# A recommendation kernel: its top tower cut by tiles of 128, with fewer gathers a step, L1 in two parts and four z buffers at the end

## Chip, cores and metric

One core of a Trainium2 chip. The metric is the device time of one launch in microseconds (us), the median over the runs.

## What is computed

A batch of 1024 rows looks up 32 embedding tables of 16 dimensions (float32). Three CIN layers follow, each for every dimension on its own, then a small tower:

```
x0 = e                                             # 1024 x 32 x 16
for W in (W0, W1, W2):
    xk = relu(einsum('bmd,bhd,mhk->bkd', x0, xk, W))   # 64 outputs a layer
    outs.append(sum(xk, axis=2))                       # sum over the 16 dims
h = concat(outs, dense_ctx)                        # 208 columns
h = relu(h @ W_top1 + b_top1)                      # 512
h = relu(h @ W_top2 + b_top2)                      # 256
y = h @ W_top3                                     # 1
```

## The kernel before

The batch is cut into 8 tiles of 128 rows, the 16 dimensions into 4 groups of 4; a tile and a group make a pair t (0 to 31), whose arrays have 512 columns. The program is a pipeline of steps p = 0 to 36, one pair a step, and each engine has its own hand-written order of the steps. In step p:

- DVE (L747 and `products`, L722) multiplies for CIN layer 2 of pair p-3 and layer 3 of pair p-5: four groups g of four row blocks each, so eight products of 128x2048 a full step (L732), alternating between the two layers. In steps 35 and 36 only layer 3 is left, four products each. Each layer has two z buffers, g % 2. So a product waits until PE has used the one before the last (`z_used`).
- PE (`step`, L885) runs for g = 0 to 3: a part of layer 1 of pair p-2 (`layer1`, L832), in some steps the `turn` of a tile (four transposes, L876), in some steps a tower unit (`tower`, L800), and then the 16 matmul halves of group g (`both_layers`, L853, or `one_layer`, L865, where just one layer is left). Layer 1 has five row blocks; up to step 7 they go as one block at g = 2, from step 8 as parts of two, two and one at g = 0, 1 and 2.
- POOL (L483) makes the layer-1 products of pair p-1 (L496), adds up the relu outputs over dimensions (`dim_sum`, L446; the last gives `zsum`), and then issues gathers of table rows for later tiles (`gather`, L431). `GATHERS` says how many after which pair: 8, but 12 after pair 3 and 9 after pairs 7 to 10. The 192 gathers of tiles 2 to 7 go in one sequence.
- ACT (L586) first evacuates a tower unit of the step before (`tower_out`, L565), then in steps 4i sorts the gathered rows of tile i (`sort_rows`, L514) and copies the turned lines out (`copy_lines`, L522), evacuates layer 1 (`relu`, L537) and spreads relu outputs into the `xk` operand of the next layer's products (`spread`, L550: half u = 0 is one of two activations, half u = 1 one of four), squares (L530), and last the relus of layers 2 and 3.
- SP stores the turned lines as a "wheel" in HBM and loads `x4` and `xb` from it ahead of time.

The turn and the tower share one PSUM bank, `turned`; each waits until ACT has copied the last content out (`lines_ready`, `part_ready`). The turn of tile i is in step 4i (of tile 1 in step 5), at g = 2.

The tower runs in units laid out by `tower_schedule` (L76). A key (p, g) says before which group of PE it stands. Before the change three parts of 256 columns (two tiles each) have eight units: four of layer 1, one for each 128 outputs (two matmuls of 256 columns), and four of layer 2, each half of the four k of one output block (two matmuls of 256). They stand at g = 3 of steps 14 to 33; the last part's four layer-2 units stand in step 34, at g = 0 to 3. Tile 6 is one unit of eight matmuls of 128 columns in step 35 and one in step 36, at g = 1. Tile 7 comes after the last step with its own code (L970 to L985), after `y` of the first seven tiles (L963).

Of the kernel before, what the change touches and what calls it, by code (L numbers as in the profile page):

```python
# [39 lines left out]
SUMS = 5  # L40
BATCH, FIELDS, DIM, HID = 1024, 32, 16, 64
P128 = 128
# [28 lines left out]

PART = 2 * P128
PARTS = [(0, PART), (PART, PART), (2 * PART, PART), (3 * PART, P128)]


def tower_schedule():  # L76

    plan = {}
    for c in range(3):
        first = 8 * c + 14  # L80
        for m in range(M1):
            plan[first + m, 3] = (1, c, m, 0, 2)
        if c < 2:
            for i in range(2 * M2):
                plan[first + M1 + i, 3] = (2, c, i // 2, 2 * (i % 2), 2)
        else:
            for i in range(2 * M2):
                plan[first + M1, i] = (2, c, i // 2, 2 * (i % 2), 2)
    plan[PAIRS + 3, 1] = (1, 3, None, 0, 2)
    plan[PAIRS + 4, 1] = (2, 3, None, 0, M1)  # L90
# [30 lines left out]
def build_program(nc, dense_t, ids, ids_picked, packs, tables, w0_fwd, w0_bwd, w1_cin, w2_cin,  # L121
                  w_top1, b_top1, w_top2, b_top2, w_top3, y_out):
    ctx = ExitStack()
    with ctx:
# [21 lines left out]
        z = sb("z", [P128, 2, 2, GROUP, COLS])  # L146
        h1 = sb("h1", [P128, M1, PART])
        h2 = sb("h2", [P128, M2, BATCH])
# [57 lines left out]
        h2_last = [xk[1][:, 1, 0:P128], acc1[:, 0:P128]]  # L206
        y_early = [acc[1][0:1, 0:2 * PART], acc[1][QUAD:QUAD + 1, 0:PART + P128]]
        y_last = acc[0][0:1, 0:P128]
# [60 lines left out]
        def parts_ended(p, g):  # L269

            return sum(1 for at, (layer, c, m, k0, ks) in TOWER.items()
                       if at < (p, g) and (layer == 1 or k0 + ks == M1))

# [239 lines left out]
        def _(act):  # L513
# [51 lines left out]
            def tower_out(p, g):  # L565

                layer, c, m, k0, ks = TOWER[p, g]
                if layer == 2 and k0 + ks < M1:
                    return
                first, width = PARTS[c]  # L570
                act.wait_ge(part_done, parts_ended(p, g) + 1)
                if layer == 1 and c == 0 and m == 0:
                    act.wait_ge(tower_loaded, 16 * 7)
                for i in range(M1 if layer == 1 else M2) if m is None else [m]:
                    at = width * (i if m is None else i % 2)
                    if layer == 1:
                        last = nc.scalar.activation(h1[:, i, 0:width], turned[:, at:at + width], ACT.Relu,  # L577
                                                    bias=bt1_sb[:, i:i + 1])
                    else:
                        last = nc.scalar.activation(h2[:, i, first:first + width], turned[:, at:at + width], ACT.Relu,  # L580
                                                    bias=bt2_sb[:, i:i + 1])
                last.then_inc(part_ready, 1)
# [71 lines left out]
            for m in range(M1):  # L654
                act.wait_ge(h1_done, m + 1)
                nc.scalar.activation(h1[:, m, 0:P128], h1_last[m], ACT.Relu, bias=bt1_sb[:, m:m + 1]).then_inc(h1_ready, 1)
            for m in range(M2):
# [8 lines left out]
        def _(dve):  # L666
# [55 lines left out]
            def products(n, t, g):  # L722
# [68 lines left out]
            dve.wait_ge(y_done, 2)  # L791
            nc.vector.tensor_copy(y_sb[:, 0:2 * PART], y_early[0]).then_inc(y_ready, 1)
            nc.vector.tensor_copy(y_sb[:, 2 * PART:BATCH - P128], y_early[1]).then_inc(y_ready, 1)


        @block.tensor
        def _(pe):
            pe.wait_ge(ident_ready, 1)

            def tower(p, g):  # L800

                layer, c, m, k0, ks = TOWER[p, g]
                first, width = PARTS[c]
                cols = slice(first, first + width)
                if layer == 1 and not m:
                    for n in range(2):
                        pe.wait_ge(summed[n], SUMS * (first + width) // P128)
                    if c == 0:
                        pe.wait_ge(tower_loaded, 16 * 7)
                same_step = sum(1 for at in range(g) if (p, at) in TOWER and at % 2 == 1)  # L810
                wait(pe, part_ready, parts_ended(p, g) - same_step)
                wait(pe, lines_ready, min(p // PPT, TILES - 1) + 1)
                for i in range(M1 if layer == 1 else M2) if m is None else [m]:
                    out = turned[:, width * (i if m is None else i % 2):][:, 0:width]
                    ms = slice(P128 * i, P128 * (i + 1))
                    for k in range(k0, k0 + ks):
                        if layer == 2:
                            last = nc.tensor.matmul(out, wt2_sb[:, k, ms], h1[:, k, 0:width], start=k == 0,  # L818
                                                    stop=k == M1 - 1)
                        else:  # L820
                            rows_k = P128 if k == 0 else HID + DIM
                            last = nc.tensor.matmul(out, wt1_sb[0:rows_k, k, ms], zsum[k][0:rows_k, cols],  # L822
                                                    start=k == 0, stop=k == 1)
                if layer == 1 or k0 + ks == M1:
                    last.then_inc(part_done, 1)

# [38 lines left out]
            def one_layer(n, t, bank, g):  # L865

                pe.wait_ge(z_ready[n], GROUPS * t + g + 1)
                for v in range(GROUP):
                    k = GROUP * g + v
                    for c in range(2):  # L870
                        last = nc.tensor.matmul(acc[bank][HID * c:HID * (c + 1), 0:CHUNK], weights[n][:, k, :],  # L871
                                                z[:, n, g % 2, v, CHUNK * c:CHUNK * (c + 1)],
                                                start=k == 0, stop=k == 2 * MT - 1)
# [11 lines left out]
            def step(tile, j):  # L885
# [74 lines left out]
            wait(pe, r_ready[2], PAIRS - 1)  # L960
            for n, (out, cols) in enumerate(zip(y_early, (slice(0, 2 * PART), slice(2 * PART, BATCH - P128)))):
                for k in range(M2):
# [13 lines left out]
            for k in range(M1):  # L976
                pe.wait_ge(h1_ready, k + 1)
                for m in range(M2):
                    last = nc.tensor.matmul(h2_last[m], wt2_sb[:, k, P128 * m:P128 * (m + 1)], h1[:, k, 0:P128],
                                            start=k == 0, stop=k == M1 - 1)  # L980
# [69 lines left out]
```

## Time and profile before

| what | value |
|---|---|
| median of 3 runs (lowest to highest) | 634.67 us (633.84 to 635.31) |
| the profiled execution's own time | 632.85 us |
| its span, first to last instruction | 631.0 us |
| PE, DVE, ACT, POOL busy | 597.0, 590.6, 335.0, 438.3 us |
| granted TensorE clock, mean | 1.000 |

The profile is of one execution. PE is TensorE's matmuls, PEld its weight loads (they overlap PE), DVE VectorE, ACT ScalarE, POOL GpSimd; L732 is line 732 of the kernel. In a timeline "x2" counts instructions merged into one piece; a float32 matmul has two records on PE, so a unit of two matmuls is x4. "[1.59 <-POOL z L496]" is the idle time before the piece and what ended it. The ends of matmuls are modelled, and a piece overlaps the next by up to 0.1 us; the chain of waits shows the net times.

### The profile page before, as it was taken

How to read it: one execution, taken by the hardware profiler on the slowest of the kernel's cores; microseconds unless marked ns; L12 is line 12 of the kernel's file. 1: busy time of each engine (PE TensorE's matmuls, PEld its weight loads, DVE VectorE, ACT ScalarE, POOL GpSimd, SP SyncE). 2: the span in 40 equal slices, each digit the busy share in tenths (PEclk: the TensorE clock that was granted, in tenths of full speed). 3: DMA queues.
4: the chain of work that ended last, by engine and by line, in shares of the span. 5: the costliest groups of instructions: out<-in, count | busy, mean ns of one | idle time of the engine just before them, and what ended most of it. 6: DMA issues, size and time to landing. Idle time of an engine off the chain costs nothing.

```text
span 631.0 us, 8822 instructions
## 1 busy us (share of the span) xinstructions
PE 597.0 (95%) x3210; PEld 255.0 (40%) x3210; DVE 590.6 (94%) x293; ACT 335.0 (53%) x599; POOL 438.3 (69%) x351
## 2 busy tenths in 40 slices
PE   7888988899999899999999999999999999998988
PEld 6755333333333334333333333333333333333355
DVE  5689999899999999999999999999999999999874
ACT  0345544566545456665555556666555555666242
POOL 7777888888888878888888888887883355320020
DMA  8587593248433644348433744347432724300000
GB/s 297 133 288 249 149 323 123 102 105 288 148 107 93 223 140 156 136 107 279 138 113 91 237 139 155 136 116 271 152 113 73 253 111 151 133 1 1 1 2 1
DMA packets 49054, 92.01 MB, mean 146 GB/s; under 512 B 12865, under 2 KB 35857, under 8 KB 40818
## 3 DMA queue, kind: packets, MB, share of 16 engines
q1 hardware_dynamic: 39554, 88.61, 41.4%
q0 software_dynamic: 7584, 1.96, 2.7%
q10 hardware_dynamic: 1872, 0.88, 0.6%
q8 instruction: 26, 0.43, 0.3%
q14 instruction: 18, 0.15, 0.1%
HBM read 81.70 MB, written 9.70 MB: 145 GB/s over the span
## 4 chain that ended last, share of the span: by engine, by line
PE 63%; POOL 16%; DMA 5%; issue 5%; DVE 5%; SPq 3%; ACT 1%; ACTq 0%; POOLq 0%; DVEq 0%
PE acc_l L860 47%; PE acc_l L845 8%; POOL rows L441 8%; POOL z L496 6%; DVE z L732 3%; PE turned L818 2%; DMA wheel<-lines 2%; PE turned L822 2%; POOL zacc L456 2%; SPq L322 2%; DMA x<-wheel 2%; PE acc_l L871 1%; DMA xb<-pack 1%; DVE rows L706 1%; SPq L366 1%
## 5 line engine op out<-in xcount | busy, mean ns | idle before, releaser
L732 DVE TENSOR_TENSOR z<-xb,xk 128x2048 f32<-128x2048 f32 x256 | 565.0, 2279 | 21.5 <-PE acc_l L860 12.4
L860 PE MATMUL acc_l<-z,w_sb 128*64 128x512 f32 x1920 | 435.6, 595 | 9.5 <-DVE z L732 8.3
L441 POOL DMA_INDIRECT rows<-tbl,ids_sb x224 | 216.1, 965 | 68.5 <-issue 66.8
L860 PEld LDWEIGHTS acc_l<-z,w_sb 128*64 128x64 f32 x1920 | 140.5, 137 | 244.6 <-issue 240.4
L496 POOL TENSOR_TENSOR z<-x,xb 128x2048 f32<-128x2048 f32 x29 | 132.5, 4569 | 43.2 <-DMA xb<-wheel 42.8
L561 ACT ACTIVATE xk<-r 32x512 f32<-32x512 f32 x256 | 151.6, 592 | 18.7 <-DVE z L732 14.9
L543 ACT ACTIVATE r<-acc_l 64x256 f32<-64x256 f32 x72 | 27.2, 377 | 184.0 <-PE acc_l L845 177.9
L845 PE MATMUL acc_l<-z,w_sb 128*64 128x256 f32 (+1 forms) x640 | 86.5, 384 | 9.2 <-POOL z L496 5.2
L557 ACT ACTIVATE xk<-r 64x512 f32<-64x512 f32 x128 | 76.2, 596 | 6.0 <-DVE z L732 3.5
L845 PEld LDWEIGHTS acc_l<-z,w_sb 128*64 128x64 f32 (+1 forms) x640 | 44.5, 135 | 74.8 <-issue 61.5
L456 POOL TENSOR_TENSOR zacc<-zacc,r 128x512 f32<-128x512 f32 (+1 forms) x31 | 39.6, 1279 | 42.2 <-ACT r L547 33.8
L547 ACT ACTIVATE r<-acc_l 64x512 f32<-64x512 f32 x60 | 35.5, 591 | 4.1 <-PE acc_l L860 2.6
L871 PE MATMUL acc_l<-z,w_sb 128*64 128x256 f32 x256 | 30.7, 384 | 3.3 <-DVE z L732 3.3
L456 POOL TENSOR_TENSOR zacc<-r 128x512 f32<-128x512 f32 (+1 forms) x16 | 20.4, 1274 | 15.7 <-ACT r L547 15.7
L871 PEld LDWEIGHTS acc_l<-z,w_sb 128*64 128x64 f32 x256 | 17.6, 136 | 15.5 <-DVE z L732 6.9
L527 ACT ACTIVATE lines<-turned 128x512 f32<-128x512 f32 x8 | 4.8, 597 | 34.3 <-PE turned L882 34.3
L518 ACT ACTIVATE rows_t<-rows 128x512 f32<-128x512 f32 x8 | 5.0, 626 | 33.2 <-DVE rows L706 20.2
L534 ACT ACTIVATE z<-x 32x512 f32<-32x512 f32 x32 | 20.1, 630 | 4.7 <-DMA x<-wheel 4.0
L830 PE MATMUL acc_l<-ident 128*128 128x128 f32 x132 | 17.5, 297 | 1.7 <-POOL ident L473 1.7
L830 PEld LDWEIGHTS acc_l<-ident 128*128 128x128 f32 x132 | 17.0, 211 | 2.6 <-POOL ident L473 1.7
L818 PE MATMUL turned<-h,wt_sb 128*128 128x256 f32 (+1 forms) x64 | 15.6, 374 | 2.0 <-ACT h L577 2.0
L478 POOL DMA_INDIRECT rows<-tbl,ids_sb x13 | 13.2, 1013 | 4.7 <-issue 3.7
(67 smaller groups left out, 140.4 us busy)
## 6 DMA issues: line engine op xcount, KB each, us to landing
xb<-wheel SPq DMA_DIRECT2D x63, 1024.0 KB, 5.0
x<-wheel SPq DMA_DIRECT2D x124, 64.0 KB
rows<-tbl,ids_sb POOLq DMA_INDIRECT x237
wheel<-lines SPq DMA_DIRECT2D x12, 160.0 KB
wheel<-lines SPq DMA_DIRECT2D x7, 256.0 KB
wheel<-lines SPq DMA_DIRECT2D x7, 192.0 KB
wheel<-lines SPq DMA_DIRECT2D x6, 224.0 KB
xb<-pack SPq DMA_DIRECT2D x1, 1152.0 KB, 10.1
```

What stands on the lines that cost most here:

```text
L441: pool.indirect_dma_start(out=rows[:, tile % 2, n, :], out_offset=None, in_=tables[n], in_offset=bass.IndirectOffsetOnAxis(ap=ids_sb[:, n: ...
L456: pool.tensor_tensor(zacc[n][:, :], first, out[:, jj, :], ALU.add).then_inc(summed[n], 1)
L496: pool.tensor_tensor(z1[:, slot, 0:L1_FULL, :], x4[:, slot, :].unsqueeze(1).broadcast_to([P128, L1_FULL, COLS]), xb[:, s, 0:L1_FULL, :], A ...
L547: last = nc.scalar.activation(r[n][:, jj, :], sums[side:side + HID, :], ACT.Relu)
L557: last = nc.scalar.activation(xk[n][QUAD * q:QUAD * (q + 2), 0, :], r[n][:, jj, :], ACT.Copy)
L561: last = nc.scalar.activation(xk[n][QUAD * q:QUAD * (q + 1), 1, :], r[n][k0:k0 + QUAD, jj, :], ACT.Copy)
L732: nc.vector.tensor_tensor(z[:, n, g % 2, :, :], xb[:, s, v0:v0 + GROUP, :], xk[n][:, u, :].unsqueeze(1).broadcast_to([P128, GROUP, COLS]), ...
L818: last = nc.tensor.matmul(out, wt2_sb[:, k, ms], h1[:, k, 0:width], start=k == 0, stop=k == M1 - 1)
L830: nc.tensor.matmul(bank[:, 0:P128], ident[:, :], ident[:, :], start=True, stop=True)
L845: last = nc.tensor.matmul(acc1[HID * c:HID * (c + 1), 0:CHUNK], w0_sb[0:rows_k, k, :], z1[0:rows_k, slot, k, CHUNK * c:CHUNK * (c + 1)], s ...
L860: last = nc.tensor.matmul(acc[bank][HID * n:HID * (n + 1), :], weights[n][:, k, :], z[:, n, g % 2, v, :], start=k == 0, stop=k == 2 * MT - 1)
L871: last = nc.tensor.matmul(acc[bank][HID * c:HID * (c + 1), 0:CHUNK], weights[n][:, k, :], z[:, n, g % 2, v, CHUNK * c:CHUNK * (c + 1)], st ...
```

## The change

Five things. (1) The tower goes by tiles of 128 rows: each tile 0 to 5 has four units at g = 3 of steps 4i + 10 to 4i + 13, two of layer 1 with two output blocks each and two of layer 2 with one output block and all four k; each unit is four matmuls of 128 columns. Tile 6 has its four units at (34, 1), (34, 3), (35, 2) and (36, 1). (2) On ACT the unit of (34, 1) is evacuated between the two spreads of step 34. (3) Pairs 7 to 10 lose their ninth gather; the sequence ends a step later. (4) Layer 1 on PE stands in two parts (two blocks at g = 1, three at g = 2) in steps 5 and 7 to 11; steps up to 4 and step 6 keep the one block at g = 2, and steps from 12 the three parts. (5) For the last two pairs, groups 2 and 3 of layer 3 use the z buffers of layer 2, so layer 3 has four. `h1` shrinks from 256 to 128 columns; the early y is cut at 512 as before.

```diff
-PARTS = [(0, PART), (PART, PART), (2 * PART, PART), (3 * PART, P128)]
 def tower_schedule():
     plan = {}
...
+    for tile in range(TILES - 1):
+        first = PPT * tile + 10
+        units = [(1, tile, (0, 1)), (1, tile, (2, 3)), (2, tile, (0,)), (2, tile, (1,))]
+        if tile < TILES - 2:
+            places = [(first + i, 3) for i in range(4)]
         else:
+            places = [(PAIRS + 2, 1), (PAIRS + 2, 3), (PAIRS + 3, 2), (PAIRS + 4, 1)]
+        plan.update(zip(places, units))
     return plan
-GATHERS = {DVE_PAIRS: TPC + 4} | {t: TPC + 1 for t in range(2 * PPT - 1, 3 * PPT - 1)}
+GATHERS = {DVE_PAIRS: TPC + 4}
...
+        def l1_parts(p):
+            if p <= PPT or p == PPT + 2:
+                return {2: range(L1_TILES)}
+            if p < 3 * PPT:
+                return {1: range(2), 2: range(2, L1_TILES)}
+            return {g: range(2 * g, min(2 * g + 2, L1_TILES)) for g in range(GROUPS - 1)}
+
+        def z_side(n, t, g):
+            return 0 if n == 1 and t >= PAIRS - 2 and g > 1 else n
...
 ACT, tower_out and step:
+                for i, m in enumerate(ms):
+                    out, bias = ((h1[:, m, :], bt1_sb) if layer == 1 else (h2[:, m, bass.ts(tile, P128)], bt2_sb))
+                    last = nc.scalar.activation(out, turned[:, bass.ts(i, P128)], ACT.Relu, bias=bias[:, m:m + 1])
...
-                for g in range(GROUPS):
-                    if (p - 1, g) in TOWER and p - 1 < PAIRS + 3:
-                        tower_out(p - 1, g)
+                if p <= PAIRS + 2 and (p - 1, 3) in TOWER:
+                    tower_out(p - 1, 3)
...
                 if in_range(t2):
                     spread(1, t2, j, 0)
+                if p == PAIRS + 2:
+                    tower_out(p, 1)
...
                 if in_range(p - 1):
                     squares(p - 1)
-                if p >= PAIRS + 3 and (p, 1) in TOWER:
-                    tower_out(p, 1)
+                if p >= PAIRS + 2:
+                    for g in range(2, GROUPS) if p == PAIRS + 2 else range(GROUPS):
+                        if (p, g) in TOWER:
+                            tower_out(p, g)
 DVE, products:
-                wait(dve, z_used[n], GROUPS * t + g - 1)
-                nc.vector.tensor_tensor(z[:, n, g % 2, :, :], xb[:, s, v0:v0 + GROUP, :],
+                if t < PAIRS - 2 or n == 0:
+                    wait(dve, z_used[n], GROUPS * t + g - 1)
+                elif t == PAIRS - 2:
+                    if g < 2:
+                        dve.wait_ge(z_used[1], GROUPS * t + g - 1)
+                    else:
+                        dve.wait_ge(z_used[0], GROUPS * PAIRS)
+                else:
+                    dve.wait_ge(z_used[1], GROUPS * (t - 1) + g + 1)
+                nc.vector.tensor_tensor(z[:, z_side(n, t, g), g % 2, :, :], xb[:, s, v0:v0 + GROUP, :],
 PE, tower and step:
+                for i, m in enumerate(ms):
+                    for k in range(2 if layer == 1 else M1):
...
+                        last = nc.tensor.matmul(turned[:, bass.ts(i, P128)], weight, data, start=k == 0,
+                                                stop=k == (2 if layer == 1 else M1) - 1)
...
-                    if p < 2 * PPT:
-                        if g == 2:
-                            layer1(p - 2, j % 2)
-                    elif g < GROUPS - 1 and in_range(p - 2):
-                        layer1(p - 2, j % 2, range(2 * g, min(2 * g + 2, L1_TILES)))
+                    if g in l1_parts(p) and in_range(p - 2):
+                        layer1(p - 2, j % 2, l1_parts(p)[g])
```

## Rows read from the trace of the kernel before

**Rows 1.** The page, engines' busy time and the chain's share by engine.
```profile
PE 597.0 (95%) x3210; PEld 255.0 (40%) x3210; DVE 590.6 (94%) x293; ACT 335.0 (53%) x599; POOL 438.3 (69%) x351
...
PE 63%; POOL 16%; DMA 5%; issue 5%; DVE 5%; SPq 3%; ACT 1%; ACTq 0%; POOLq 0%; DVEq 0%
```

**Rows 2.** Windows of one step (us; busy us by engine; clock; DMA).
```profile
258.80:276.77 17.97, 17.97 (x93) 6.82 (x93) 17.97 (x9) 10.70 (x20) 15.51 (x14) 1.00 0.31 90
...
294.20:311.78 17.58, 17.47 (x89) 6.64 (x89) 17.58 (x9) 10.33 (x19) 14.99 (x14) 1.00 0.46 150
```

**Rows 3.** Timeline of DVE, steps 9 to 15 (start, us, what, count, idle before).
```profile
133.91 44.04 DVE L732 TENSOR_TENSOR z<-xb,xk 128x2048 f32<-128x2048 f32 x20 [1.39 <-PE acc_l L860]
178.33 35.25 DVE L732 TENSOR_TENSOR z<-xb,xk 128x2048 f32<-128x2048 f32 x16 [0.38 <-PE acc_l L860]
214.78 35.25 DVE L732 TENSOR_TENSOR z<-xb,xk 128x2048 f32<-128x2048 f32 x16 [1.20 <-PE acc_l L860]
250.40 11.08 DVE L732 TENSOR_TENSOR z<-xb,xk 128x2048 f32<-128x2048 f32 x5 [0.36 <-PE acc_l L860]
```

**Rows 4.** Timeline of DVE from the last full steps to the end.
```profile
559.20 26.45 DVE L732 TENSOR_TENSOR z<-xb,xk 128x2048 f32<-128x2048 f32 x12
...
601.59 4.49 DVE L732 TENSOR_TENSOR z<-xb,xk 128x2048 f32<-128x2048 f32 x2 [2.29 <-PE acc_l L860]
...
618.31 2.29 DVE L732 TENSOR_TENSOR z<-xb,xk 128x2048 f32<-128x2048 f32 x1 [1.51 <-PE acc_l L871]
```

**Rows 5.** Timeline of ACT, the sorts of tiles 2 and 3.
```profile
128.85 0.63 ACT L518 ACTIVATE rows_t<-rows 128x512 f32<-128x512 f32 x1 [9.15 <-DMA rows<-tbl,ids_sb]
...
196.81 0.63 ACT L518 ACTIVATE rows_t<-rows 128x512 f32<-128x512 f32 x1 [3.65 <-DMA rows<-tbl,ids_sb]
```

**Rows 6.** Timeline of PE, steps 6 to 13.
```profile
88.48 2.50 PE L845 MATMUL acc_l<-z,w_sb 128*64 128x256 f32 x20
...
129.54 0.66 PE L882 MATMUL turned<-ident,rows_t 128*128 128x128 f32 x4 [1.10 <-ACT rows_t L518]
...
200.32 0.66 PE L882 MATMUL turned<-ident,rows_t 128*128 128x128 f32 x4
...
210.19 1.08 PE L845 MATMUL acc_l<-z,w_sb 128*64 128x256 f32 x8 [1.59 <-POOL z L496]
```

**Rows 7.** Timeline of POOL, a gather, the products of pairs 16 and 20.
```profile
126.51 0.94 POOL L441 DMA_INDIRECT rows<-tbl,ids_sb  x1 [0.30 <-issue]
...
290.66 4.58 POOL L496 TENSOR_TENSOR z<-x,xb 128x2048 f32<-128x2048 f32 x1
...
358.74 4.57 POOL L496 TENSOR_TENSOR z<-x,xb 128x2048 f32<-128x2048 f32 x1
```

**Rows 8.** Chain of waits in the tail (start, us, what).
```profile
584.00 3.58 PE acc_l L860 x16
587.59 1.06 PE turned L818 x4
...
605.90 1.90 PE acc_l L871 x16
...
614.40 1.98 PE turned L818 x16
...
622.60 1.81 PE acc_l L963 x7
```

**Rows 9.** Groups by line and shape, weight loads of the tower's second layer.
```profile
L818 PEld LDWEIGHTS turned<-h,wt_sb 128*128 128x128 f32 x64 | 10.0, 189 | 12.8 <-issue 12.2
```

**Rows 10.** Timeline of PE, two tower units of the tail.
```profile
582.90 1.10 PE L818 MATMUL turned<-h,wt_sb 128*128 128x256 f32 x4 [1.99 <-ACT h L577]
...
603.88 0.46 PE L822 MATMUL turned<-zsum,wt_sb 128*128 128x128 f32 x2 [0.63 <-ACT h L580]
```

**Rows 11.** Timeline of ACT, steps 34 and 35.
```profile
596.84 2.40 ACT L561 ACTIVATE xk<-r 32x512 f32<-32x512 f32 x4 [9.90 <-DVE z L732]
601.55 1.21 ACT L547 ACTIVATE r<-acc_l 64x512 f32<-64x512 f32 x2 [2.31 <-PE acc_l L860]
```

More of the change, by code:

```diff
@@ L146, in build_program @@
         z = sb("z", [P128, 2, 2, GROUP, COLS])
-        h1 = sb("h1", [P128, M1, PART])
+        h1 = sb("h1", [P128, M1, P128])
         h2 = sb("h2", [P128, M2, BATCH])
@@ L269, in parts_ended @@
         def parts_ended(p, g):
-            return sum(1 for at, (layer, c, m, k0, ks) in TOWER.items()
-                       if at < (p, g) and (layer == 1 or k0 + ks == M1))
+            return sum(1 for at in TOWER if at < (p, g))
+        def l1_parts(p):
[6 more added lines that the diff above has]
+            return 0 if n == 1 and t >= PAIRS - 2 and g > 1 else n
         def steps(step, first=0):
@@ L565, in tower_out @@
             def tower_out(p, g):
[L567 to L570, printed above, removed]
+                layer, tile, ms = TOWER[p, g]
                 act.wait_ge(part_done, parts_ended(p, g) + 1)
-                if layer == 1 and c == 0 and m == 0:
+                if layer == 1 and tile == 0:
                     act.wait_ge(tower_loaded, 16 * 7)
[L574 to L581, printed above, removed]
+                for i, m in enumerate(ms):
+                    out, bias = ((h1[:, m, :], bt1_sb) if layer == 1 else (h2[:, m, bass.ts(tile, P128)], bt2_sb))
+                    last = nc.scalar.activation(out, turned[:, bass.ts(i, P128)], ACT.Relu, bias=bias[:, m:m + 1])
                 last.then_inc(part_ready, 1)
@@ L655, in _ @@
                 act.wait_ge(h1_done, m + 1)
-                nc.scalar.activation(h1[:, m, 0:P128], h1_last[m], ACT.Relu, bias=bt1_sb[:, m:m + 1]).then_inc(h1_ready, 1)
+                nc.scalar.activation(h1[:, m, :], h1_last[m], ACT.Relu, bias=bt1_sb[:, m:m + 1]).then_inc(h1_ready, 1)
             for m in range(M2):
@@ L791, in _ @@
             dve.wait_ge(y_done, 2)
[L792 to L793 removed]
+            nc.vector.tensor_copy(y_sb[:, 0:COLS], y_early[0]).then_inc(y_ready, 1)
+            nc.vector.tensor_copy(y_sb[:, COLS:BATCH - P128], y_early[1]).then_inc(y_ready, 1)
         @block.tensor
@@ L800, in tower @@
             def tower(p, g):
[L802 to L805, printed above, removed]
+                layer, tile, ms = TOWER[p, g]
+                cols = bass.ts(tile, P128)
+                if layer == 1 and ms[0] == 0:
                     for n in range(2):
-                        pe.wait_ge(summed[n], SUMS * (first + width) // P128)
-                    if c == 0:
+                        pe.wait_ge(summed[n], SUMS * (tile + 1))
+                    if tile == 0:
@@ L809, in tower @@
                         pe.wait_ge(tower_loaded, 16 * 7)
[L810 to L819, printed above, removed]
-                        else:
-                            rows_k = P128 if k == 0 else HID + DIM
-                            last = nc.tensor.matmul(out, wt1_sb[0:rows_k, k, ms], zsum[k][0:rows_k, cols],
-                                                    start=k == 0, stop=k == 1)
@@ L824, in tower @@
-                if layer == 1 or k0 + ks == M1:
-                    last.then_inc(part_done, 1)
+                wait(pe, part_ready, parts_ended(p, g))
+                pe.wait_ge(lines_ready, min(p // PPT, TILES - 1) + 1)
+                for i, m in enumerate(ms):
+                    for k in range(2 if layer == 1 else M1):
+                        if layer == 1:
+                            rows_k = P128 if k == 0 else HID + DIM
+                            weight, data = wt1_sb[0:rows_k, k, bass.ts(m, P128)], zsum[k][0:rows_k, cols]
+                        else:
+                            weight, data = wt2_sb[:, k, bass.ts(m, P128)], h1[:, k, :]
+                        last = nc.tensor.matmul(turned[:, bass.ts(i, P128)], weight, data, start=k == 0,
+                                                stop=k == (2 if layer == 1 else M1) - 1)
@@ L827, in keep_warm @@
+                last.then_inc(part_done, 1)
             def keep_warm(count, bank):
@@ L960, in _ @@
             wait(pe, r_ready[2], PAIRS - 1)
-            for n, (out, cols) in enumerate(zip(y_early, (slice(0, 2 * PART), slice(2 * PART, BATCH - P128)))):
+            for n, (out, cols) in enumerate(zip(y_early, (slice(0, COLS), slice(COLS, BATCH - P128)))):
                 for k in range(M2):
@@ L978, in _ @@
                 for m in range(M2):
-                    last = nc.tensor.matmul(h2_last[m], wt2_sb[:, k, P128 * m:P128 * (m + 1)], h1[:, k, 0:P128],
+                    last = nc.tensor.matmul(h2_last[m], wt2_sb[:, k, P128 * m:P128 * (m + 1)], h1[:, k, :],
                                             start=k == 0, stop=k == M1 - 1)
```

16 lines of the change are left out of this document (2 added, 14 removed).

## Prediction

> **What bounds the kernel now.** First the page's engine line [rows 1]: PE is busy 95% of the 631.0 us span and DVE 94%, so no slack is wide anywhere; the chain that ended last lies 63% on PE and 16% on POOL. Such averages hide stages, so I cut the span into steps, one per pair. In windows of one step in the middle [rows 2] a step with a tower unit takes 17.58 us: DVE is busy for all of it, PE for 17.47. With a turn as well, PE is full and the step takes 17.97. So in the middle DVE sets the pace, PE has 0.11 us to spare, and a turn costs 0.4. The granted clock is 1.00 (2.4 GHz) throughout. DVE's timeline [rows 3] gives the price of a product: 20 of them in 44.04 us less the last one's 2.28, by 19, is 2.20 us, so 8 make 17.6. It also has the early stops: before 133.91 (1.39), 178.33 (0.38), 214.78 (1.20) and 250.40 (0.36), the last three 1.9 together. Later DVE runs with hardly a gap until 585.65, and the tail, steps 34 to 36, is where it stands still again [rows 4].
>
> **The change, part by part.**
>
> *L1 in two parts or earlier in steps 5 and 7.* This looks like a gain and should be none. ACT sorts the rows of tile 2 at 128.85, after 9.15 us of waiting for a gather [rows 5]; that is why PE's turn of step 8 comes at 129.54 (waiting 1.10) and DVE's step 9 at 133.91 [rows 3, 6]. The gather is POOL's: the last of tile 2 was issued at 126.51, 0.30 after the one before it [rows 7]; POOL issues back to back there and the change does not touch its work before pair 7. Whatever steps 5 to 8 win or lose is swallowed by that wait. They may even lose: L1 of step 5 moved ahead of group 1 meets POOL's product for pair 3 earlier, but some 2 us are absorbed before 133.91. Price 0; cover: that gather wait; without the cover about 2 us either way.
>
> *L1 in steps 8 to 11: three parts from group 0 become two from group 1.* A whole L1 block is 2.50 us of PE [rows 6], two of its five tiles 1.0 (1.08 in the row of step 13), the other three 1.5. DVE may write only two groups ahead. A group of eight matmul pairs is 3.58 us of PE [rows 8] against 4.40 of DVE, so about 0.9 of extra work between two groups is free, and about 0.4 more is carried over before DVE waits. 1.5 is over by 0.1 to 0.25: in steps 9, 10 and 11 I expect DVE to wait about 0.23 each, +0.7. In exchange L1 no longer waits for POOL at group 0 in step 11, which removes the 0.38 stop.
>
> *Eight gathers a step.* Pairs 7 to 10 had nine. Each is 0.95 plus 0.30 of issue [rows 7], so POOL is 3.75 us earlier with its product of pair 10 and 5 us with that of pair 11. PE waited 1.59 for POOL in step 13 [rows 6], which is the 1.20 stop of DVE, and the 0.36 at 250.40 is the same thing in step 15. Both go. The four gathers move behind. What is late next: the last gather of tile 3 is now the fourth after POOL's product of pair 10 and no longer the first, but three fewer stand before it, so it lands at the same moment and ACT sorts at 196.8 as before [rows 5]. The turn was at 200.32 [rows 6] and stays near 200 to 201: 3 us of slack. For the later tiles I go by pace: with eight gathers POOL's products of pairs 16 and 20 stand at 290.66 and 358.74 [rows 7], 68.1 us for four steps against DVE's 70.5, so POOL gains 0.6 us a step and the slack grows.
>
> *Units in steps 10 to 13 as well.* The first unit was in step 14. 1.06 us of PE each fits in steps 10, 11 and 13; step 12 has a turn too and loses the usual 0.4. Sum of the early part: −0.38 −1.20 −0.36 +0.7 +0.4 = −0.8; followed group by group, which also counts a backlog of PE that disappears by step 16, I get −0.9. I take −0.9, ends +0.8 and −1.9 (every stop gone, nothing paid).
>
> *The unit itself: four matmuls of 128 columns where two of 256 stood.* A wide unit is 1.06 [rows 8]. A narrow one never stands alone in this trace; the nearest row is the block of eight narrow matmuls on the same weights, 1.98 [rows 8], so half of it 0.99. With the same edges as a wide unit I take 1.06. Lower bound 0.99. Upper bound: a narrow matmul as dear as a wide one, 0.53, so a unit of 2.12. I stay at the near row because it has the same shape and weights. So steps 14 to 33, one unit a step before and after, cost 0. ACT gets two 128-column activations for one of 256 in L1, hidden in the waits that it has.
> The Trainium skill, page "TensorE: Matmul & The Clock Gate", Part 3, section "The mechanism", says that a weight load overlaps matmuls in flight only where the row groups differ; here they don't, so each extra load would stand in the open. The trace disagrees: the narrow block has 16 loads of 0.19 [rows 9], 3.0 us, inside 1.98.
>
> *The tail.* Before: four wide units in step 34, a narrow block of eight in each of steps 35 and 36; 4.24 and twice 1.98 [rows 8], 8.2 us of PE. After: four narrow units, 4.2. That is −4.0. Two waits of PE for ACT on the one `turned` buffer, 1.99 and 0.63 [rows 10], go too, since units now lie a group or more apart: −2.6. Sum −6.6, if DVE can follow. DVE's lower limit: 12 products from 585.65 end at 612.1, and it ended at 620.6 [rows 4], so it has 8.5 to give. That is the bound on one side, and nothing won from the waits, −4.0, a bound on the other. Followed through in the old clock: PE does group 0 of step 34 from 581.4, a unit to 586.0, group 1 to 589.6, group 2 from DVE's 590.05 to 593.6, a unit to 594.7, group 3 to 598.3 (it was 601.4). DVE runs free to 596.65, then waits for that end as it did at 601.59 [rows 4], and goes on at 598.6: 600.8, 603.0, 605.2, 607.4, 609.6, 611.8, 614.0. ACT is in time: its two relus (1.21) follow 598.5 [rows 11], the first copy for pair 31 ends at 602, and its four quarter copies (2.40) after 605.2 end at 607.6, before 609.6. The unit of step 34 between the two spreads costs ACT under 1 us at 587, where it used to idle for 9.90 [rows 11]; put behind them, it would hold PE's second unit until after 597. The four z buffers let PE be one unit (1.06) late in steps 35 and 36 without stopping DVE, whose product takes 2.2 against a group's 1.90 [rows 8]; with two buffers each unit would stop it about 0.8, so this part carries some 1.5 of the sum. PE's last group ends at 616.2 instead of 622.6 [rows 8]; the 8.4 us behind it are untouched. I take −6.3.
>
> **Sum.** −0.9 − 6.3 = −7.2 on the profiled execution's 632.85 (span 631.0 and 1.85 around it), so 625.65. That run is 1.8 below the median of 634.67; the same difference gives 627.5.
>
> **Rivals.**
> *A. The narrow unit is dearer.* Condition: loads in the open, which is the skill's rule of above. Four more loads per unit at 0.19 [rows 9] make 1.82. PE's step is then 17.47 + 0.76 = 18.2, so +0.65 in each of 24 steps, 15.6, and 3.0 in the tail: +18.6 − 7.2 = +11.4, 646.1, slower. The change turns to a loss from a unit of about 1.4. Against it: 16 loads within 1.98. Half way, a unit of 1.2, would give up about 1.5 to 2 us. Chance of a loss 0.05.
> *B. Rows come late.* If the fourth gather after the product lands behind the turn, every tile pins PE as tile 2 does now. 1.4 us in each of tiles 3 to 7 is 7.0: 634.5, no change. For: tile 3 has only 3 us. Against: POOL gains 0.6 a step. 0.06.
> *C. The tail hands over badly.* A wait of ACT or DVE takes the place of the removed ones (the spreads wait on DVE, DVE on PE, PE's unit on ACT), and only the 4.0 of PE work or less is won, with the early part at 0: −3.5, 631.2. For: DVE stops at 601.59 for 2.29 already and my path keeps such a stop. 0.17.
> *D. More is won.* DVE runs through the tail with one stop of under 0.5 and loses no time early: −8.5 − 1.5, 624.7. Against: group 3 of step 34 cannot end before 598. 0.12.
>
> **How the numbers follow.** The likeliest case, −5 to −8.5, has 0.60: 626.2 to 629.7 around 627.5. C and D are inside the range, 624.3 to 631.4; A, B are left out. A measurement of this kernel can tell about 0.2%, 1.3 us. Faster by more: likeliest, C, D, most of it 0.88. Same: B and the poor end of C, 0.07. Slower: A, 0.05.
>
> **What would show it.** Step 9 of DVE still begins near 133.9, after the sort of tile 2 near 128.9. The stops of 1.20 and 0.36 are gone; small ones of 0.2 stand in steps 9 to 12. Steps 16 to 33 keep 17.6, a unit 1.06, a turn step 18.0. From the last product of step 33 to the end it takes 6.3 less; DVE has one stop of about 2 near the start of step 35. I am wrong if units take over 1.15, if ACT's sort holds a turn after step 8, or if DVE stops in step 36.

## The result, and the profile after

The changed kernel takes 628.85 us in the median of 19 runs (626.48 to 632.33), the kernel before, timed beside it, 633.79 (19 runs, 631.54 to 636.08). The ratio is 0.9923, interval 0.9909 to 0.9938: 4.9 us faster, where −7.2 was forecast. The forecast time, 627.5 us, is nearer (1.35 us too low) than the forecast gain (2.3 us too large), because the kernel before measured 633.79 in this comparison and not 634.67.

| | before | changed |
|---|---|---|
| profiled execution, own time | 632.85 us | 626.48 us |
| its span | 631.0 us | 624.3 us |
| DVE idle before its products (L732 / L738), all | 21.5 us | 15.1 us |

The profiled execution of the changed kernel is the fastest of its 19, so the pair of profiles shows 6.4 us and the medians 4.9. A second set of six runs of the same kernel (below) has a median of 628.82, and its profile (628.67 us) is nearer the median.

The page's engine line and its chain by engine, of the changed kernel, answer to [rows 1]:

```profile
PE 597.4 (96%) x3306; PEld 260.0 (42%) x3306; DVE 590.7 (95%) x293; ACT 339.2 (54%) x617; POOL 436.8 (70%) x351
...
PE 62%; DVE 18%; POOL 9%; issue 4%; DMA 4%; SPq 2%; ACT 0%; DVEq 0%; POOLq 0%; ACTq 0%
```

PE has as much work as before; what went is waiting. The timeline of DVE in the changed kernel (start, us, instruction, count, idle before) answers to [rows 3, 4]:

```profile
57.01 13.28 DVE L738 TENSOR_TENSOR z<-xb,xk 128x2048 f32<-128x2048 f32 x6 [0.33 <-ACT xk L560]
71.77 4.49 DVE L738 TENSOR_TENSOR z<-xb,xk 128x2048 f32<-128x2048 f32 x2 [1.49 <-PE acc_l L861]
...
134.06 17.67 DVE L738 TENSOR_TENSOR z<-xb,xk 128x2048 f32<-128x2048 f32 x8 [2.96 <-PE acc_l L861]
151.90 17.67 DVE L738 TENSOR_TENSOR z<-xb,xk 128x2048 f32<-128x2048 f32 x8 [0.16 <-PE acc_l L861]
169.74 4.49 DVE L738 TENSOR_TENSOR z<-xb,xk 128x2048 f32<-128x2048 f32 x2 [0.17 <-PE acc_l L861]
...
210.48 70.48 DVE L738 TENSOR_TENSOR z<-xb,xk 128x2048 f32<-128x2048 f32 x32 [0.16 <-PE acc_l L861]
...
598.36 15.47 DVE L738 TENSOR_TENSOR z<-xb,xk 128x2048 f32<-128x2048 f32 x7 [1.95 <-PE acc_l L861]
```

The stops of 0.38, 1.20 and 0.36 are gone, small ones of 0.16 have come, step 9 starts at 134.06 (before 133.91; that these agree is luck, as the table under "Layer 1 as before" shows), and the tail has one stop of 1.95, after which seven products run without a gap. There is a new stop of 1.49 in step 5.

The chain of waits in the tail of the changed kernel (start, us, what) answers to [rows 8]:

```profile
593.61 1.09 PE turned L824 x8
594.70 3.63 PE acc_l L861 x16
598.33 0.02 issue
598.36 2.30 DVE z L738
600.65 0.04 issue
600.70 1.95 PE acc_l L872 x16
602.65 1.09 PE turned L824 x8
603.73 3.60 PE acc_l L872 x32
607.34 0.04 issue
607.38 1.95 PE acc_l L872 x16
609.33 1.09 PE turned L824 x8
610.42 5.41 PE acc_l L872 x48
615.83 1.81 PE acc_l L960 x7
```

A narrow unit is 1.09. The last group ends at 615.83; reckoned from the end of group 1's products of step 34 (585.65 before, 585.33 here, where group 2's start) the tail went from 36.95 to 30.50 us, −6.45.

### The profile page after: what moved, and what is told of

It reads as the page before. It is cut to its first block, busy times and chain, and to the rows that moved or that the text cites. A ratio compares the mean times of both kernels' runs of the same rounds, so it can differ in the third digit from the quotient of the medians.

```text
span 624.3 us, 9038 instructions
## 1 busy us (share of the span) xinstructions
PE 597.4 (96%) x3306; PEld 260.0 (42%) x3306; DVE 590.7 (95%) x293; ACT 339.2 (54%) x617; POOL 436.8 (70%) x351
## 4 chain that ended last, share of the span: by engine, by line
PE 62%; DVE 18%; POOL 9%; issue 4%; DMA 4%; SPq 2%; ACT 0%; DVEq 0%; POOLq 0%; ACTq 0%
PE acc_l L861 46%; DVE z L738 16%; PE acc_l L846 8%; POOL rows L444 5%; PE turned L824 4%; POOL z L499 3%; PE acc_l L872 2%; DMA wheel<-lines 1%; DMA xb<-wheel 1%; SPq L325 1%; DVE rows L704 1%; SPq L369 1%; POOL zacc L459 1%; DMA xb<-ids_picked 1%; PE turned L883 1%
## 5 line engine op out<-in xcount | busy, mean ns | idle before, releaser
L738 DVE TENSOR_TENSOR z<-xb,xk 128x2048 f32<-128x2048 f32 x256 | 564.9, 2280 | 15.1 <-PE acc_l L861 9.8
L861 PEld LDWEIGHTS acc_l<-z,w_sb 128*64 128x64 f32 x1920 | 138.6, 137 | 241.8 <-issue 232.4
L872 PE MATMUL acc_l<-z,w_sb 128*64 128x256 f32 x256 | 30.5, 384 | 2.3 <-DVE z L738 2.3
L872 PEld LDWEIGHTS acc_l<-z,w_sb 128*64 128x64 f32 x256 | 17.6, 137 | 14.3 <-DVE z L738 6.1
L824 PEld LDWEIGHTS turned<-h,wt_sb 128*128 128x128 f32 x112 | 13.6, 191 | 10.5 <-issue 10.5
```

Of the source, the lines that this page charges most:

```text
L738: nc.vector.tensor_tensor(z[:, z_side(n, t, g), g % 2, :, :], xb[:, s, v0:v0 + GROUP, :], xk[n][:, u, :].unsqueeze(1).broadcast_to([P128, ...
L824: last = nc.tensor.matmul(turned[:, bass.ts(i, P128)], weight, data, start=k == 0, stop=k == (2 if layer == 1 else M1) - 1)
L861: last = nc.tensor.matmul(acc[bank][HID * n:HID * (n + 1), :], weights[n][:, k, :], z[:, n, g % 2, v, :], start=k == 0, stop=k == 2 * MT - 1)
```

## Experiments

Each is timed beside the kernel before in its own group; the ratio is that of the means. Its interval is 0.0015 to 0.0031 to either side, 1 to 2 us, and a difference between two changed kernels is uncertain by some 2 us. Differences below are of the medians; taken by the ratios to the kernel before, single ones come out up to 1 us otherwise. Smaller differences rest on the profiles.

| kernel | median, us | ratio to before (interval) |
|---|---|---|
| changed again | 628.82 | 0.9918 (0.9892 to 0.9944) |
| layer 1 as before | 624.89 | 0.9853 (0.9823 to 0.9883) |
| two z buffers | 629.78 | 0.9937 (0.9911 to 0.9962) |
| nine gathers | 628.14 | 0.9918 (0.9888 to 0.9949) |
| unit behind the spreads | 635.66 | 1.0023 (1.0007 to 1.0038) |
| step 5 whole | 626.84 | 0.9894 (0.9864 to 0.9923) |
| turn first in step 5 | 626.30 | 0.9872 (0.9851 to 0.9894) |
| units twice | 648.54 | 1.0219 (1.0188 to 1.0250) |
| layer 1 as before, nine gathers | 627.40 | 0.9902 (0.9878 to 0.9927) |
| layer 1 as before, gathers first | 624.20 | 0.9845 (0.9820 to 0.9870) |
| the same, second unit earlier | 623.57 | 0.9844 (0.9818 to 0.9870) |
| before, step 5 split | 635.80 | 1.0035 (1.0016 to 1.0055) |

### The changed kernel again

No edit.

> The changed kernel once more, as the reference of this group. If the prediction's steps are sound, the profiled execution shows -6.4 in the tail and between -0.3 and -0.9 before it, and the ratio is near 0.9905. Rival (the clock): executions with a mean granted clock of 1.000 lie near a span of 625, and every 0.003 that is missing adds about 2 us; then the ratio of medians stays near 0.992 and the spread of the changed kernel is the clock's.

Ratio 0.9918. The tail is as forecast in this profile too (the one stop of 1.95, and again 30.5 us from group 2 of step 34 to the end of the last group). The part before it is not: group 2 of step 34 starts at 587.77, which is 2.1 us later than in the profile before, where 0.3 to 0.9 earlier was expected; in the first profile of the changed kernel it started at 585.33, 0.3 earlier. The start of this execution was late too (DVE begins step 5 at 59.16, before at 57.30), but that of layer 1 as before, next, was as late (59.58) and its group 2 of step 34 starts at 584.19, 1.5 earlier than before. The ratio stayed near 0.992, as the rival said; what the clock has to do with it is told at the end.

### Layer 1 as before

```diff
-            if p <= PPT or p == PPT + 2:
-                return {2: range(L1_TILES)}
-            if p < 3 * PPT:
-                return {1: range(2), 2: range(2, L1_TILES)}
+            if p < 2 * PPT:
+                return {2: range(L1_TILES)}
```

> Layer 1 laid out as before (whole to step 7, three parts from step 8), all else changed. By the steps of the prediction the two parts cost DVE about 0.16 in each of steps 9, 10 and 11, and steps 5 to 8 are covered by the wait for tile 2's rows: 0.5 us less than the changed kernel, and step 9 starts at the same 134. Rival: the two parts bring what they look made for, the stops of 1.0 at steps 8 and 9 and the wait for POOL in step 11 come back, 1 to 2 us more.

3.9 us below the changed kernel. The sign is my theory's and the size is not: I had priced these parts at 0 and +0.7. The timeline of DVE, first of the changed kernel again:

```profile
136.50 17.67 DVE L738 TENSOR_TENSOR z<-xb,xk 128x2048 f32<-128x2048 f32 x8 [3.23 <-PE acc_l L861]
...
212.92 70.48 DVE L738 TENSOR_TENSOR z<-xb,xk 128x2048 f32<-128x2048 f32 x32 [0.16 <-PE acc_l L861]
```

and of layer 1 as before:

```profile
134.29 74.87 DVE L736 TENSOR_TENSOR z<-xb,xk 128x2048 f32<-128x2048 f32 x34 [0.94 <-PE acc_l L859]
209.33 70.48 DVE L736 TENSOR_TENSOR z<-xb,xk 128x2048 f32<-128x2048 f32 x32 [0.16 <-PE acc_l L859]
```

From step 9 to group 1 of step 13 it takes 76.42 against 75.04, so the two parts cost 1.4 us. And step 9 itself starts 2.2 us later. I had called its start pinned by POOL's gathers and POOL's work untouched. One correction is needed to follow this: in step 5 the turn of tile 1 stands at group 1, in both kernels, and not at group 2 like the other turns. Before the change layer 1, at group 2, stood behind it; the change puts the first part of layer 1 ahead of it. The chain of waits from 64 us on in the changed kernel again:

```profile
64.02 4.59 POOL z L499
68.61 0.04 issue
68.65 1.08 PE acc_l L846 x8
69.74 0.60 PE turned L883 x4
70.36 0.61 ACT lines L530
...
72.02 1.63 ACTq L325
73.68 4.75 DMA wheel<-lines
```

then the timeline of SP, with the loads of `x4` and `xb` for pair 4:

```profile
78.44 1.71 SPq L369 DMA_DIRECT2D x<-wheel  x4
80.19 0.91 SPq L362 DMA_DIRECT2D xb<-wheel  x2
```

Read downwards: the first part of layer 1 in step 5 waits for POOL's product of pair 3; the turn of tile 1 stands behind it on PE; ACT copies the lines, the wheel is stored, `x4` and `xb` are loaded from it, and only then can POOL's product of pair 4 start. The timeline of POOL has the wait itself, in the changed kernel again

```profile
85.28 4.55 POOL L499 TENSOR_TENSOR z<-x,xb 128x2048 f32<-128x2048 f32 x1 [1.80 <-DMA xb<-wheel]
```

and with layer 1 as before

```profile
83.08 4.55 POOL L497 TENSOR_TENSOR z<-x,xb 128x2048 f32<-128x2048 f32 x1 [0.44 <-DMA xb<-wheel]
```

Of the 2.20 us between these two starts 1.36 is the longer wait; the other 0.84 is that POOL came to pair 3 later in this execution, at 64.02 against 63.18. The start of an execution varies by more than that, so a single row proves little. For comparison, the kernel before had no wait there (timelines of PE and POOL):

```profile
65.60 0.66 PE L882 MATMUL turned<-ident,rows_t 128*128 128x128 f32 x4
...
82.86 4.55 POOL L496 TENSOR_TENSOR z<-x,xb 128x2048 f32<-128x2048 f32 x1
```

The same places in the profiles of this and the next three runs (us):

| profile of | POOL pair 3 | turn of tile 1 | POOL waits | POOL pair 4 | ACT sorts tile 2 | DVE step 9 |
|---|---|---|---|---|---|---|
| before | 63.40 | 65.60 | none | 82.86 | 128.85 | 133.91 |
| changed | 61.86 | 67.50 | 1.59 | 82.89 | 129.01 | 134.06 |
| changed again | 64.02 | 69.67 | 1.80 | 85.28 | 131.45 | 136.50 |
| layer 1 as before | 63.18 | 67.80 | 0.44 | 83.08 | 129.24 | 134.29 |
| step 5 whole | 63.30 | 66.66 | none | 82.77 | 128.87 | 133.92 |
| turn first | 62.68 | 64.98 | none | 82.13 | 128.36 | 133.62 |
| before, step 5 split | 63.34 | 69.09 | 1.14 | 83.95 | 130.16 | 136.91 |

Two distances are the same in every row: from POOL's pair 3 to its pair 4 it takes 19.44 to 19.47 and the wait, and from there to the sort 46.0 to 46.2. So POOL's wait is paid in full at the sort. DVE's step 9 follows the sort by 5.05 us, by 5.26 in turn first and by 6.75 in the last row, where the clock was low (below). The second row also shows why the changed kernel's own profile hid this: POOL was 1.5 us early at pair 3 there, by chance, and the wait of 1.59 used it up.

The next three runs try this theory.

### Step 5 whole

```diff
-            if p <= PPT or p == PPT + 2:
+            if p <= PPT + 2:
```

> Layer 1 of step 5 whole at group 2 as before; steps 7 to 11 keep the two parts. New theory (the turn): in step 5 the first part of layer 1 stands ahead of the turn of tile 1 and waits for POOL's product of pair 3, so the turn, the lines, the wheel's stores, the load for POOL's product of pair 4 and with it all later gathers come about 1.7 us later, and tile 2's rows with them. Then this kernel is 1.7 to 2.2 us below the changed one, POOL's wait before the product of pair 4 is near 0.3, and about 1.5 more are left between it and the kernel with layer 1 as before. Rival (the small stops): the two parts of steps 8 to 11 alone cost the 3.9 us, and this one gains under 0.5.

2.0 us below the changed kernel (1.8 by the ratios, near the limit of what the timing can tell); POOL's product of pair 4 starts at 82.77 with no wait, ACT sorts tile 2 at 128.87 (131.45 in the changed kernel again), and 1.95 us are left to the kernel with layer 1 as before.

### The turn first

```diff
+                    if p == PPT + 1 and g == 1:
+                        turn(1)
                     if g in l1_parts(p) and in_range(p - 2):
                         layer1(p - 2, j % 2, l1_parts(p)[g])
-                    if turn_in(p) and g == (1 if p == PPT + 1 else 2):
+                    if turn_in(p) and g == 2 and p != PPT + 1:
                         turn(turn_in(p))
```

> Step 5 keeps the two parts, but the turn of tile 1 stands ahead of the first. By the theory of the turn DVE still stops by about 1.5 in step 5, but POOL's chain is as early as before, so the time is that of the kernel with step 5 whole, within 0.3. Rival: the stop of DVE in step 5 itself is what costs, then it equals the changed kernel.

626.30, 2.5 below the changed kernel (3.2 by the ratios, clear of both intervals) and 0.5 below the kernel with step 5 whole, inside the intervals. This run separates DVE's stop from the turn best. The timeline of DVE:

```profile
73.53 4.49 DVE L738 TENSOR_TENSOR z<-xb,xk 128x2048 f32<-128x2048 f32 x2 [3.68 <-PE acc_l L861]
...
133.62 17.67 DVE L738 TENSOR_TENSOR z<-xb,xk 128x2048 f32<-128x2048 f32 x8 [0.75 <-PE acc_l L861]
```

DVE stands still for 3.68 us in step 5, more than in any other kernel, and step 9 starts at 133.62, earlier than in the changed one. The stop is absorbed, as predicted; the late turn is not. That it is 3.68 and not about 1.5 is in part the clock's doing. PE waited for POOL, and behind that gap the first part of layer 1 took 1.95 us instead of 1.08 and group 1 behind it 4.48 instead of 3.65, at a granted clock of 0.50 from about 68 to 70 us:

```profile
67.29 1.95 PE L846 MATMUL acc_l<-z,w_sb 128*64 128x256 f32 x8 [1.65 <-POOL z L499]
```

### The kernel before with step 5 split

```diff
-                    if p < 2 * PPT:
+                    if p == PPT + 1:
+                        if g in (1, 2):
+                            layer1(p - 2, j % 2, range(2) if g == 1 else range(2, L1_TILES))
+                    elif p < 2 * PPT:
```

> The kernel before with one thing changed: layer 1 of step 5 in two parts from group 1. By the theory of the turn this alone makes tile 1's turn, POOL's product of pair 4 and tile 2's rows 1.5 to 2 us later, and the kernel before 1.3 to 2 us slower. Rival: nothing, as step 9 waits anyway.

1.0035, 2.2 us slower (2.8 by the medians), the interval clear of 1. The same wait stands in POOL's timeline:

```profile
83.95 4.55 POOL L496 TENSOR_TENSOR z<-x,xb 128x2048 f32<-128x2048 f32 x1 [1.14 <-DMA xb<-wheel]
```

The profile taken is no clean picture of it. It had a late start, so that PE's group 0 of step 5 ended only at 68.29, and of the turn's delay the split itself is the 0.86 between that and the turn. Tile 2's rows are sorted 1.3 us later than before, and step 9 is 3.0 later, since the clock was at half level behind the turn of tile 2 and the two groups there took 8.78 us instead of 7.09. In return the stops of 0.38 and 1.20 are gone, as POOL has more time, and the span is 1.3 longer. That the split costs time rests on the timing; that it goes through the turn rests on the two runs above.

### Nine gathers, in both layouts

```diff
-GATHERS = {DVE_PAIRS: TPC + 4}
+GATHERS = {DVE_PAIRS: TPC + 4} | {t: TPC + 1 for t in range(2 * PPT - 1, 3 * PPT - 1)}
```

> Nine gathers after pairs 7 to 10 again, all else changed. By the steps of the prediction POOL's products of pairs 11 and 13 are late for layer 1 in steps 13 and 15 and DVE stops by 1.2 and 0.4 again: 1.3 to 1.6 more. Rival: the narrow slack of PE is what limits these steps and the stops only change their name: 0 to 0.3.

On the changed kernel: no loss (0.7 below, within the noise); one stop of 0.31 in step 15. My 1.3 to 1.6 did not come. The same edit on the kernel with layer 1 as before:

> The kernel with layer 1 as before, and nine gathers after pairs 7 to 10 again. On the changed kernel the ninth gathers cost nothing. If that was because the two parts and the late step 9 gave POOL time, the stops of step 11, 13 and 15 (0.4, 1.2, 0.4) return here: 1.3 to 1.9 more than with layer 1 as before. Rival: the gathers never mattered, 0 to 0.3.

2.5 us more (3.1 by the ratios, which are from two groups), and the stops are back in DVE's timeline:

```profile
178.05 31.02 DVE L736 TENSOR_TENSOR z<-xb,xk 128x2048 f32<-128x2048 f32 x14 [0.39 <-PE acc_l L859]
...
214.59 35.25 DVE L736 TENSOR_TENSOR z<-xb,xk 128x2048 f32<-128x2048 f32 x16 [0.88 <-PE acc_l L859]
...
250.23 31.02 DVE L736 TENSOR_TENSOR z<-xb,xk 128x2048 f32<-128x2048 f32 x14 [0.39 <-PE acc_l L859]
```

So eight gathers are worth what was forecast or more, but only where PE and DVE are early enough to need them. In the changed kernel the small stops and the late step 9 give POOL that time; how much each of the two gives was not tried. The stop of 0.38 in step 11, which the prediction gave to the new layout of layer 1, is gone in layer 1 as before too, with eight gathers, and back here with nine: the gathers alone remove it.

### Two z buffers

```diff
-            return 0 if n == 1 and t >= PAIRS - 2 and g > 1 else n
+            return n
...
-                if t < PAIRS - 2 or n == 0:
+                if t < PAIRS or n == 0:
```

> Two z buffers to the end, all else changed. By the steps of the prediction DVE stops by 0.7 to 0.8 behind each of the units of steps 35 and 36 and the last group ends 1.5 to 1.9 later. Rival: PE is the limit of the tail and the buffers are idle capacity, 0.

The median is 1.0 higher. In DVE's timeline the seven products that ran in 15.47 us are now cut twice:

```profile
600.26 6.68 DVE L738 TENSOR_TENSOR z<-xb,xk 128x2048 f32<-128x2048 f32 x3 [1.95 <-PE acc_l L861]
607.63 6.78 DVE L738 TENSOR_TENSOR z<-xb,xk 128x2048 f32<-128x2048 f32 x3 [0.69 <-PE acc_l L872]
615.03 2.29 DVE L738 TENSOR_TENSOR z<-xb,xk 128x2048 f32<-128x2048 f32 x1 [0.62 <-PE acc_l L872]
```

From 600.26 to 617.32 is 17.06, 1.6 more: the term of 1.5 holds.

### The unit behind both spreads

```diff
-                if p == PAIRS + 2:
-                    tower_out(p, 1)
                 if in_range(t1):
                     spread(0, t1, (j - 2) % PPT, 1)
                 if in_range(t2):
                     spread(1, t2, j, 1)
+                if p == PAIRS + 2:
+                    tower_out(p, 1)
```

> ACT copies the unit of (34, 1) out behind both spreads of step 34, all else changed. By the prediction ACT then stands behind DVE's last product of step 34 plus four copies, near 597, PE's second unit starts there and not at 593.5, and group 3 of step 34 ends some 3.5 us later: 3 to 3.5 more. Rival: the wait is absorbed as PE idles elsewhere in the tail, under 1.

6.8 us more (6.3 by the ratios), twice what I said. Timeline of PE:

```profile
600.81 0.80 PE L824 MATMUL turned<-zsum,wt_sb 128*128 128x128 f32 x2 [3.79 <-ACT h L576]
...
602.82 5.23 PE L861 MATMUL acc_l<-z,w_sb 128*64 128x512 f32 x16
```

and windows over the same stretch (us; busy us of PE, PEld, DVE, ACT, POOL; granted clock; DMA):

```profile
593.00:597.00 4.00, 3.63 (x16) 1.26 (x16) 4.00 (x3) 0.00 (x0) 0.00 (x0) 1.00 0.01 4
597.00:600.80 3.80, 0.02 (x1) 0.00 (x0) 2.81 (x2) 2.99 (x6) 0.00 (x0) 0.79 0.00 0
600.80:604.00 3.20, 3.19 (x12) 2.31 (x14) 0.00 (x0) 0.62 (x2) 0.00 (x0) 0.50 0.00 0
604.00:608.00 4.00, 4.00 (x16) 1.16 (x14) 0.00 (x0) 0.00 (x0) 0.00 (x0) 0.75 0.00 0
```

The wait is there (3.79 us; the unit starts 3.9 later than its place in the changed kernel). During it the granted clock fell to 0.50, which is 1.2 GHz, and the unit took 2.0 instead of 1.09, the group behind it 5.06 instead of 3.48: 2.5 us that no term of mine had. DVE's stop grew from 1.95 to 8.31, just these sums.

### Units twice

```diff
-                for i, m in enumerate(ms):
+                for i, m in [(i, m) for i, m in enumerate(ms) for _ in range(2 if p < PAIRS + 2 else 1)]:
```

> Each tower unit of steps 10 to 33 issues each of its matmul groups twice (the same results). A unit becomes about 1.98 for 1.09. If PE has only the 0.1 us of slack per step that was read, 24 steps grow by 0.78 each, 19 us in all. Rival: the buffers between DVE and PE hide it, under 8.

19.7 us above the changed kernel. PE is busy for all of 241 to 600 us, DVE for 344.3 of these 359. A doubled unit takes 1.98 from its start at 302.33 to the next group at 304.31, so the four narrow matmuls added cost 0.9, and 24 of them with 0.1 us of slack each make 19: PE's slack was read rightly. It is also the price of rival A: units of 1.98 in steps 10 to 33 would have cost 20 us.

### A faster version

After pair 6 POOL issues its gathers ahead of its sums, on top of layer 1 as before:

```diff
+                if t == 2 * PPT - 2:
+                    gather(TPC, 2 * FIELDS + 4 + TPC * (t - DVE_PAIRS))
                 for n in range(2):
                     lag = 4 + 2 * n
...
-                if t >= DVE_PAIRS:
+                if t >= DVE_PAIRS and t != 2 * PPT - 2:
```

> The kernel with layer 1 as before, and after pair 6 POOL issues its eight gathers ahead of its sums, so the last row of tile 2 lands about 3.9 us earlier. By the step theory ACT's sort and the turn of step 8 no longer wait, DVE's stop of 0.94 before step 9 goes, and nothing else moves: 0.8 to 0.9 less than with layer 1 as before, about 624.0. Rival: the sums or the product of pair 7 become late instead, no gain.

624.20, 0.7 less, inside the noise; but the timeline of DVE has no stop at all where step 9 starts (in this profile POOL waited 1.39 before its product of pair 4 although layer 1 is as before: the clock was at half level from 42 to 49 us, the start was late, and a late start delays the turn as well):

```profile
116.49 92.45 DVE L738 TENSOR_TENSOR z<-xb,xk 128x2048 f32<-128x2048 f32 x42 [1.03 <-PE acc_l L861]
```

On top of that the second unit of step 34 one group earlier (`places = [(PAIRS + 2, 1), (PAIRS + 2, 2), ...]`):

> The kernel with the gathers first, and the second unit of step 34 ahead of group 2 instead of group 3. PE idles 0.46 there, so group 3 of step 34 ends 0.2 to 0.5 earlier and DVE's stop of 1.95 shrinks by as much: 0.2 to 0.5 less. Rival: ACT copies it out only behind the last product of step 34 and a later unit waits: 0 or more.

623.57; in its profile, with a span of 621.8, DVE's stop in the tail is 1.46 instead of 1.95. The timing cannot tell these last two apart from each other or from layer 1 as before. All three beat both kernels, the last with a ratio of 0.9844.

## Why the prediction was right or wrong

The direction and the range held. The gain was 2.3 us smaller than forecast, and what was wrong lies in the terms of the early part. That the first profile of the changed kernel agreed with the forecast there, with step 9 at 134.06, was luck.

- **The tail, −6.3.** Right: −6.45 in the profile. DVE's one stop (1.95, said about 2), the price of a narrow unit (1.09, said 1.06), the share of the four z buffers (1.6, said 1.5) and the two spreads with the unit between them came out as worked.
- **Steps 16 to 33, 0.** Right: 32 products in 70.48 and a stop of 0.16 recur there, the pace of the profile before within 0.3 us from step 15 to 34 (there 152 products took 335.25), and units twice shows that what a unit grows beyond PE's 0.1 us of slack is paid.
- **Layer 1 earlier in step 5, 0.** This is the step that failed. The sentence was that the change does not touch POOL's work before pair 7, and that POOL issues back to back. I followed DVE and PE through the moved part and not the turn queued behind it on PE. The turn of tile 1 had stood ahead of layer 1 and now stands behind a part of it that waits for POOL's product of pair 3: it starts at 67.50 and 69.67 in the two profiles of the changed kernel, 65.60 before. Through lines, wheel and the loads of pair 4 POOL then waits 1.59 and 1.80 us where it had issued back to back, and tile 2's rows are late by that. It costs 2.0 to 2.5 by two runs that undo it in different ways (1.8 and 3.2 by the ratios), and 2.2 by the run that adds it to the kernel before. The other half, that DVE's own stop is absorbed, was right.
- **Two parts in steps 8 to 11, +0.7.** The mechanism was right, the size was not: 1.4 in the profiles; the 1.95 between the medians is no better than 2 us either way. I counted three stops of 0.23. In the trace there are five more than with layer 1 as before, from step 10 to 12, twice a step where a unit stands too. Each costs about 0.25, the 0.16 shown and 0.09 by which products in a row overlap (2.29 alone, 2.20 in a row). So the single stop was priced well and the count was wrong.
- **Units in steps 10 to 13, +0.4.** No run takes these out alone. With layer 1 as before DVE has one stop of 0.16 between step 9 and step 17, so the turn with a unit costs near 0.25 there.
- **Eight gathers, −1.9 with step 11.** Right for a kernel that is early (2.5 by the runs) and nothing in this one. The reading is that two other parts of the change had slowed the engines that they serve. The terms were added as if each stood alone.
- **Rival A** is out, by the units of 1.09. **B** did not occur after tile 2, whose rows did become later: from tile 3 on the sort is 4.5 to 6.2 us ahead of the turn. **C** did not occur; the 2.3 us are not missing in the tail. The time of **D** was reached only by the kernels with layer 1 as before, and not in D's way, since DVE keeps its stop of 1.95 in the tail.

Where the expected gain went: the tail brought 6.45 and the medians show 4.9, so the early part cost some 1.5 and did not gain 0.9. The two profiles stand on either side of that (−0.3 and +2.1). With layer 1 as before the kernel is 8.7 faster than the one before in its group, 6.45 of it tail and 2.2 early (1.5 in its profile).

The Trainium skill's rule of the prediction, that a weight load overlaps a matmul only on other row groups ("TensorE: Matmul & The Clock Gate", Part 3, "The mechanism"), is not borne out: a doubled unit runs its 16 loads, of 0.19 us each, in 1.98 us. The same section also lets a load go ahead of matmuls when it goes to the background weight buffer; no run here shows which buffer the loads use.

## What to carry to other kernels

When work is moved ahead on an in-order engine, and it waits for something, list everything queued behind it and follow each to its last reader, on other engines and through DMA; here the short transposes behind it mattered, the matmuls beside it didn't. And compare two profiles by distances between their rows: the start of these executions varied by up to 3.8 us (DVE begins step 5 at 56.58 to 60.39), which made one late row look on time. An absorbed stop is absorbed only as far as nothing that feeds the pinning engine stands in it. Savings that serve the same engine don't add: undo the parts one at a time, as one of them may be hiding the worth of another.

## What had not been expected of the hardware

Gaps on PE can cost more than their length. In the run with the unit behind the spreads the clock went to half level in a gap of 3.79 us, and stayed there until about 606, some 5 us after it. In the run with two z buffers it is seen at tile 2's turn, behind a gap of 2.38 us (windows, columns as above):

```profile
124.00:128.00 4.00, 3.82 (x24) 1.58 (x20) 4.00 (x3) 0.00 (x0) 2.99 (x4) 1.00 0.07 6
128.00:130.00 2.00, 0.00 (x0) 0.00 (x0) 2.00 (x2) 0.48 (x1) 1.49 (x2) 0.94 0.12 7
130.00:132.00 2.00, 1.80 (x6) 1.01 (x8) 1.37 (x1) 0.80 (x3) 1.39 (x3) 0.50 0.06 5
```

Four of the fourteen profiles have this fall at tile 2's turn: two z buffers, unit behind the spreads (gap of 2.72 us), units twice (2.36) and before, step 5 split (1.29). In the last two the two groups behind the turn took 8.78 us instead of 7.09, so it cost 1.7. The changed kernel (2.14), its repeat (2.41) and the kernel before (1.10 [rows 6]) do not have it. In turn first the clock fell behind a gap of 1.65 in step 5. So the length of the gap alone does not decide. Other falls lie near the start, whatever the layout: the 0.997 of the changed kernel's repeat is all from 41 to 46 us, and layer 1 as before, step 5 whole and gathers first have one between 40 and 50 too.

The mean granted clock of an execution goes with its time: the changed kernel's 25 executions average 626.9 us at a mean clock of 1.000 (5 of them), 628.6 at 0.997 (12) and 630.2 at 0.995 (5); the kernel before averages 632.7 at 1.000 (17 of 45), 633.7 at 0.997 (6) and 634.5 at 0.995 (16). So the change is worth 5.7 us at a clock of 1.000, 5.1 at 0.997 and 4.3 at 0.995. Of the 16 executions with layer 1 as before and eight gathers 9 were at 1.000, and there the others are hardly slower (624.3 against 623.9). Some of the missing gain thus goes with a clock that falls more often in the changed kernel. That the longer gap before the turn is the reason is not shown: no run changed the gap alone, and part of the falls stand elsewhere.
